# Constant products between the small pieces of the last batch

**Profile.** How to read it: one execution, slowest core, us unless ns; L and a number is a source line. 1 busy time by engine, 2 the same in 40 slices (tenths; PEclk the granted TensorE clock), 3 DMA queues, 4 the chain that set the end, 5 groups by cost and what they waited for, 6 DMA issues and landing times.

```text
span 978.2 us, 28088 instructions
## 1 busy us (share of the span) xinstructions
PE 960.1 (98%) x8582; PEld 773.8 (79%) x8582; DVE 909.9 (93%) x1666; ACT 887.7 (91%) x3183; POOL 759.9 (78%) x746
## 2 busy tenths in 40 slices
PE   8999999999999999999999999999999999999995
PEld 7777888778888878888877888877888887888874
DVE  6999999999999999999999999999999999999972
ACT  4999999999999999999999999999999999999872
POOL 2777988888888788878878878887888878877862
PEclk9999999999999999999999999999999999999997
DMA  7276775666676666676666676666677666667560
GB/s 267 53 164 139 172 163 135 142 151 138 157 172 140 138 151 138 145 177 146 138 152 138 139 172 159 137 145 146 138 161 169 139 137 153 138 149 173 136 145 11
DMA packets 58467, 143.32 MB, mean 147 GB/s; under 512 B 16960, under 2 KB 25664, under 8 KB 58432
## 3 DMA queue, kind: packets, MB, share of 16 engines
q1 hardware_dynamic: 58432, 142.89, 63.2%
HBM read 6.50 MB, written 4.19 MB: 11 GB/s over the span
## 4 chain that ended last, share of the span: by engine, by line
PE 93%; DVE 2%; SPq 2%; ACT 1%; issue 1%; DMA 0%; POOL 0%; POOLq 0%; DVEq 0%; ACTq 0%
PE o_ps L487 24%; PE st_ps L462 21%; PE extra_ps L521 9%; PE qk_ps L428 6%; PE qk_ps L429 6%; PE qk_ps L430 6%; PE xv_ps L442 4%; PE extra_ps L358 3%; PE xv_ps L444 3%; PE xv_ps L443 3%; PE extra_ps L543 2%; SPq L313 2%; PE extra_ps L556 2%; PE extra_ps L558 1%; PE xv_ps L358 1%
## 5 line engine op out<-in xcount | busy, mean ns | idle before, releaser
L1795 POOL TENSOR_TENSOR probs<-probs,inv_sum 128x1024 f32<-128x1024 f32 x256 | 484.4, 1896 | 115.2 <-DVE inv_sum L1315 108.0
L850 ACT ACTIVATE probs<-st_ps,neg_max 128x256 f32<-128x256 f32 x1024 | 476.9, 496 | 33.7 <-DVE neg_max L1307 31.8
L1307 DVE TENSOR_REDUCE neg_max<-st_ps 128x4 f32<-128x1024 f32 x256 | 308.6, 1206 | 11.3 <-PE st_ps L462 10.5
L1326 DVE STREAM_TRANSPOSE probs_b<-probs 128x1024 f32<-128x1024 f32 x252 | 309.2, 1230 | 1.1 <-POOL probs L1795 1.1
L487 PE MATMUL o_ps<-probs_t,v_sb 128*64 128x256 f32 x2048 | 249.3, 385 | 1.2 <-DVE o_lo L1341 0.7
L850 ACT ACTIVATION_READ_ACCUMULATOR probs<-st_ps,neg_max 128x1 f32 x1024 | 231.5, 226 | 0.0
L487 PEld LDWEIGHTS o_ps<-probs_t,v_sb 128*64 128x64 f32 x2048 | 135.8, 136 | 80.8 <-DVE o_lo L1341 10.4
L462 PE MATMUL st_ps<-qk_hi 64*128 64x256 f32 x1024 | 162.7, 314 | 1.6 <-ACT probs L850 0.9
L836 ACT CAST qk_hi<-qk_ps 128x512 fp32r<-128x512 f32 x256 | 153.2, 599 | 11.1 <-PE qk_ps L430 6.2
L462 PE MATMUL st_ps<-qk_lo,qk_hi 64*128 64x256 f32 x1024 | 145.3, 279 | 0.0
L462 PE MATMUL st_ps<-qk_hi,qk_lo 64*128 64x256 f32 x1024 | 144.8, 278 | 0.0
(11 more groups left out here) (140 smaller groups left out, 1946.7 us busy)
## 6 DMA issues: line engine op xcount, KB each, us to landing
probs_t<-probs_b SPq DMA_DIRECT2D x1008, 128.0 KB, 2.4
out<-x_all SPq DMA_DIRECT2D x31, 128.0 KB, 1.9
x_all<-in_x SPq DMA_DIRECT2D x1, 3840.0 KB, 17.9
probs_b<-in_w_v SPq DMA_DIRECT2D x1, 512.0 KB, 4.2
probs_b<-in_w_o SPq DMA_DIRECT2D x1, 512.0 KB, 6.6
probs_b<-in_w_q SPq DMA_DIRECT2D x1, 384.0 KB, 5.0
probs_b<-in_w_k SPq DMA_DIRECT2D x1, 384.0 KB, 5.8
x_all<-in_x SPq DMA_DIRECT2D x2, 128.0 KB, 3.1
```

The lines of the kernel that those rows point to most:

```text
L850: last = nc.scalar.activation(probs[n][:, h, j, :], st_ps[p % 2][:, (2 * h + j) * T:(2 * h + j + 1) * T], ACT.Exp, bias=neg_max[n][:, h, j ...
L1307: nc.vector.tensor_reduce(neg_max[p % N_PROBS][:, :, :].rearrange("p h j -> p (h j)"), st_ps[p % 2][:, :].rearrange("p (j s) -> p j s", j= ...
L1326: nc.vector.transpose(probs_b[chunk % 2][:, :, :, 2 * NT * n:2 * NT * (n + 1), :].rearrange("p i t n q -> p n t i q"), probs[p % N_PROBS][ ...
L1795: nc.gpsimd.tensor_tensor(probs[n][:, :, :, :].rearrange("p h j s -> p (h j) s"), probs[n][:, :, :, :].rearrange("p h j s -> p (h j) s"), ...
```

**Timings so far.**

- time, median of 3: 979.77 us
- profiled execution, own time: 980.0 us
- its span: 978.2 us
- PE busy: 960.1 us (98%)
- DVE, ACT, GpSimd busy: 909.9, 887.7, 759.9 us
- mean granted clock of PE: 0.993
- last product of the output projection starts: 962.71 us
- last store is issued: 975.80 us

**Computes.**

```python
x = x + layernorm(attention(layernorm(x)))   # softmax(Q K^T / 8) V per head, output projection, biases
# second half, t = layernorm(x):
gate = softmax(t @ gate_w.T)                 # 8 experts
base = t @ weight.T                          # 128 -> 128
t16  = einsum('nh,erh->ner', t, lora_U)      # rank 16 for each expert
lora = einsum('ne,eor,ner->no', gate, lora_V, t16)
x = x + layernorm(base + lora / 16)
```

**Modification.** Four groups of products of the constant matrix `mean_w` with itself are put into PE's program between the steps of batch 31: 2, 9, 2 and 10 products. Each group first waits for the last exponentials, the last readers of the bank; nothing reads what the products write. The function `warm_up` is as before.

```diff
             def warm_up(count):
 
                 for _ in range(count):
                     nc.tensor.matmul(st_ps[1][:, 512:512 + P], mean_w[:, :], mean_w[:, :], start=True, stop=True)
+
+            def keep_clock(count):
+
+                for h in range(2):
+                    pe.wait_ge(exp_ready[h], PAIRS * B)
+                warm_up(count)
...
             output_projection(31, GROUPS - 1, GROUPS)
+            keep_clock(2)
             transpose_y(31, free=(yt_ready, 32))
+            keep_clock(9)
             transpose_x1(31, free=(x1_ready, 32))
+            keep_clock(2)
             project_tg(31, free=(x1t_ready, 32))
+            keep_clock(10)
             transpose_u(31, free=(u_ready, 32))
             project_last_x1()
             project_last_u()
```

**Estimate beforehand.** The last 15 us were taken as a chain of single steps that nothing overlaps; savings of 0.57, 0.25 and 0.88 us at full clock sum to 1.7 us (0.17%), giving 978.1 us, range 977.2 to 979.6.

**Outcome.** The edit hardly moved the run time (-0.22%).

The median is 978.16 us (16 executions) against 980.31 us of the kernel before (16 executions, taken beside it). The ratio is 0.9978, 95% interval 0.9968 to 0.9988: 0.2% faster, or 1.2 to 3.1 us. The forecast was 978.1 us.

A forecast was written before the change was run, and what follows sets the result against it.

The forecast's parts named there:

- The clock would hold: Last batch's steps: with PE kept busy by the 23 added products, the granted clock stays at 1.00 instead of falling to 0.50.
- The products would fit into the waits: PE's waits in the last batch: at full clock each group ends before its input arrives, the ten with 0.1 to 0.3 us slack.
- Gate products, 0.57 us less: Gate products of the last batch: 1.25 us at the low clock, 0.68 at the full one.
- Transposes of u, 0.25 us less: Transposes of u in the last batch: from 0.66 us to the 0.41 us that those of x1 take.
- The four final products, 0.88 us less: Four last products of the last batch: from 4 x 0.44 us to 4 x 0.22 us at full clock.
- The way to slower: Clock falls near 967 us anyway; the ten take 4.4 us, transposes of u come 2.0 us late; 981.8 us, 0.2% up.

**Why the prediction was right, and where a term was too large.**

**The cause.** The kernel is 0.2% faster because the added products keep PE's clock at 2.4 GHz through the steps of the last batch. Before the change it had fallen to 1.2 GHz at 967.2 us, in the middle of them. Three pieces of PE's own work stand behind that fall: the gate and LoRA products (`project_tg`, "gate products" below), the transposes of u, and the four final products (`project_last_x1`, `project_last_u`). They now take less time. From the start of the transposes of y to the issue of the last store it took 12.15 us before and 10.81 us after: 1.34 us less, and the spans of the two profiled executions differ by 1.3.

Three runs tie this to the clock. With only the ten products ahead of the transposes of u the clock had fallen before they began; the gate products took 1.25 us as before, and the stretch grew to 12.95 us. With only the nine products ahead of the transposes of x1 the clock held until the middle of the final products; everything up to the fall was fast, although no new product stood beside it, everything behind it slow, and the stretch was 11.32 us. The waits alone, without products, gave no gain (ratio 1.0002, interval 0.9993 to 1.0012). Whether the two groups of two products are needed was not tested.

Each of these moments is read from one profiled execution, but the mean granted clock is there for all. Averaged over the executions it is 0.992 for the kernel before (29 executions), 0.992 with the waits alone, 0.995 with the ten, 0.994 with the nine and 0.998 with the whole change. An estimate from the trace before fits: 11 us at half speed, from 967.2 us to the end, lower the mean by 0.006, which is what lies between 0.998 and 0.992.

The Trainium skill, "TensorE: Matmul & The Clock Gate", Part 1, has the slow clock as the default that activity releases, and names two states, 1.2 and 2.4 GHz; the traces agree, with 0.50 and 1.00 as the levels on either side of each fall.

**The clock would hold: right.** The forecast took it from a stretch a little earlier, where PE was idle part of the time and kept its clock (from 952 to 954 us it was busy for 1.26 of 2 us, at 1.00). With the 23 products the granted clock was 1.00 in each window from 962 to 974 us.

**The products would fit into the waits, and so hold nothing up: right.** The nine end 0.50 us before the transposes of x1 start, the ten 0.23 us before those of u, and from the transposes of x1 to the gate products it is 0.96 us in both traces. The forecast gave the ten 0.1 to 0.3 us of slack.

**Gate products, 0.57 us less: right.** 1.25 us became 0.70.

**Transposes of u, 0.25 us less: right.** 0.66 us became 0.41.

**The four final products, 0.88 us less: mis-sized, it was 0.54.** From the end of the transposes of u to ScalarE's first square it took 1.75 us before and 1.21 after. The forecast halved all four. But two of them read u transposed, which ScalarE copies out (0.37 us) while the other two run. Those other two took 0.86 us at the slow clock and hid the copy. They take 0.45 at the fast one, and the weight load of the third product then waited 0.20 us for the copy; that product, with none running just ahead of it, takes 0.49 us on the chain, where the others take 0.22 to 0.24. When the last two products read x1 transposed, which was there already (the kernel then leaves out the LoRA part of the last batch's output), all four ran 0.22 us apart, and the stretch from the transposes of y to the last store was 0.23 us shorter. So the sum is 0.55 + 0.25 + 0.54 = 1.34 us, where the forecast had 1.7.

**The total.** 978.16 us against a forecast of 978.1 agrees better than the terms do, and that is luck. The forecast took 1.7 us off a time before of 979.77 us, the median of three executions. The 16 executions taken beside the changed kernel gave 980.31 us: the starting point was 0.5 us too low, and the gain by medians, 2.15 us, was 0.45 us larger than forecast. The two cancel. The interval of the gain is 1.2 to 3.1 us; the 1.34 us of the two traces and the forecast's 1.7 both lie in it, and the medians can't tell them apart. Part of what the medians show beyond the 1.34 us may be that the fall does not come at the same moment in each execution. With the waits alone and with the ten products alone it came at 966.1 and 966.2 us, ahead of the transposes of x1. These were slow too, 0.66 us in place of 0.41: had it come so early in the kernel before, 0.25 us more would have been there to be won. How much of the median that is was not measured.

**The way to slower.** The forecast priced a clock that falls all the same: PE 2.0 us late, 981.8 us. With the ten products alone it did fall ahead of them. PE was 1.4 us late: the clock came back at 973.0 us, so that the ten took 4.0 us on the chain and not 4.4 and the final steps were fast; the stretch was 0.80 us longer than before, and the ratio 1.0002 (0.9992 to 1.0012). The mechanism was right and its price too high.

**What to carry to other kernels.**

Where a kernel ends in a chain of small steps, compare the granted clock of that chain with the clock of the same steps in mid-kernel: the pieces of PE that stand behind a fall, and are on the chain, are all that can be won. Filler has to begin before the fall and end before the next input arrives. Filler that began behind the fall cost nearly twice its time here (ten products took 4.2 us in place of 2.4) and made PE late. When a step is halved, look at what ran beside it, since another engine's copy that was hidden by the slow step may be the next wait.

**What the runs showed of the hardware that was not expected.**

- The fall isn't tied to an instruction. Its moment is worked out from a window's share: 0.59 in the microsecond from 966 means 0.18 us at full speed and the rest at half. Counted from the start of the transposes of y, with PE's work unchanged up to then, it came 3.6, 2.6 and 2.1 us later in three traces (the kernel before, the waits alone, the ten products alone). With the nine products alone it came at 973.6 us, when PE had just begun its final pieces after 2.46 us of idle time. The Trainium skill, "TensorE: Matmul & The Clock Gate", Part 1, says that the chip's activity window runs freely and does not reset with the kernel; these three numbers agree with that.
- The clock also has short falls near the start, though PE is busy almost throughout, and how many differs between executions. The same windows of two executions, first of the kernel before and then of the one with the nine products alone (start and end, length; busy us and instructions of PE, PEld, DVE, ACT, POOL; granted clock, DMA share, GB/s):

```profile
20.00:30.00 10.00, 9.62 (x80) 7.72 (x79) 9.01 (x15) 8.30 (x31) 4.92 (x5) 1.00 0.13 43
30.00:40.00 10.00, 9.99 (x72) 8.54 (x74) 8.21 (x16) 7.94 (x26) 7.42 (x6) 0.83 0.01 3
40.00:60.00 20.00, 18.01 (x164) 14.02 (x161) 19.46 (x29) 19.87 (x73) 16.86 (x12) 1.00 0.72 165
```

```profile
20.00:30.00 10.00, 9.79 (x70) 7.70 (x70) 7.67 (x14) 7.29 (x26) 3.88 (x3) 0.83 0.08 26
30.00:40.00 10.00, 9.87 (x68) 8.55 (x67) 8.96 (x16) 7.60 (x27) 8.39 (x8) 0.75 0.01 3
40.00:60.00 20.00, 18.21 (x154) 14.11 (x152) 17.80 (x27) 18.97 (x67) 14.46 (x10) 0.96 0.63 142
```

  A share of 0.83 over 10 us is 3.4 us at the low clock. The first has 3.4 us of it, the second 3.4 + 5.0 + 1.6 = 10, and the second reached the transposes of y 2.1 us later (965.74 against 963.65) although nothing differs in their programs up to there. The other four traces fit in: three with 3.4 us at the low clock reached that place at 963.5 to 964.1 us, one with 6.8 us at 964.6. And of the 16 executions with the whole change, the three with a mean clock of 1.000 took 976.65 to 977.52 us and the one with 0.993 took 982.13. So these falls very likely make much of the spread between executions; no run changed them alone. It is why a change in the tail is read from the tail and not from two spans.
- Waits that had long been met were not free. A group of two waits in front of a piece delayed it by 0.11 us, four times, with no product between (PE's idle time ahead of the four pieces was 0.77, 2.62, 0.66 and 2.57 us against 0.66, 2.51, 0.55 and 2.46); with products behind them the delay was gone (0.14 us from the end of x1's or u's production to the start of its transposes, as before). Why was not tried.
